# Half of the last values moved ahead of the passage, a second home for one chunk's query features, and a router product in two halves

## The chip, the cores and the metric

The program runs on all 8 cores of one Trainium2 chip. Each core works on one half (2048 tokens) of one of the four sequences, with no exchange between cores. The metric is the device time of one execution, which is that of the slowest core: 658.19 us (median of 3 runs, 655.69 to 658.66) before the change.

## The reference

A layer of linear attention is followed by a selected feed-forward network. Cut to what matters:

```python
def _feature_map(x, gamma, beta):            # per head, 16 values
    xn = (x - mean) * rsqrt(var + 1e-5) * gamma + beta
    return outer(xn, xn).reshape(256) * 16 ** -0.5
q, k = x @ Wq.T, x @ Wk.T                    # 16 heads of 16
v = x @ Wv.T                                 # 16 heads of 64
qf, kf = _feature_map(q), _feature_map(k)
# chunk by chunk, causal:
att = where(mask, qf @ kf.T, 0)
o = att @ v + qf @ state ;  state = state + kf.T @ v
z = (qf * cumsum(kf)).sum(-1)
x1 = layernorm(x + (o / (z + 1e-10)) @ Wo.T)
# router: the last token of the sequence picks one of 8 experts
sel = argmax(softmax(gelu(x1[:, -1] @ Wp1 + bp1) @ Wp2 + bp2))
h = gelu(x1 @ W1[sel] + b1[sel])
y = layernorm(x1 + 0.3 * ((h @ W2[sel] + b2[sel]) @ Wo2 + bo))
```

## The kernel before, in words

Tokens go in chunks of 128. A core holds 16 chunks of its own half (numbered 0 to 15) and also reads the 16 of the other half, since the state of the attention runs over the whole sequence. The kernel is written for each engine as one program by hand, and semaphores with constant targets tie the five programs together, so the order in the source is the order on the engine.

**Stage one** (to about 201 us) goes over 32 chunks, first the other half, then the own one. TensorE projects keys and queries (`qk`, L396) and values (`values`, L431), and adds each chunk's keys times values to the state in PSUM (`state`, L446 and L449). ScalarE copies the values out (L773) and, for own chunks, the state before the chunk as `pre` (`prefix`, L801 and L802). VectorE normalises (L1036 to L1058) and forms key features in one of two buffers `kf[0]` and `kf[1]` (`key_features`, L1065 to L1078). The last chunk (number 31, the own chunk 15) has its value projection left out of this loop.

**The passage** (about 201 to 238 us) ends stage one and begins stage two in one stretch. Besides the first attention outputs it holds the work left from chunk 31: its values (`last_values`, L625, two halves w = 0 and 1 in the two banks of `p01`, each 8 matmuls of 512 columns, with copies on ScalarE at L902), its keys' contribution to the state (`last_state`, on TensorE L638 to L647 and on VectorE L1171 and L1175), the total state `STOT` for the router (`total`, L1180 and L1182), and two small products of it (`router_out`, L611 and L613).

**Stage two** (to about 375 us) takes the own chunks i = 0 to 15. For each, TensorE turns keys and queries (`kq`, L490 to L493) and query features (`qfT`, L500), multiplies scores (`scores`, L510), forms the output in two halves (`output`, L529 to L540), turns it (`oT`, L548) and multiplies by Wo (`wo`, L558). ScalarE copies turned tiles out and squares scores (L840 to L865). GpSimd masks the scores (L251). VectorE divides by z (`divide`, L1190 to L1194), adds the residual (`residual`, L1204), and makes the query features of a later chunk (`query_small`, L1104, L1065, L1071; `query_features`, L1078). Query features live in `qf[i]`: chunk 0 in the residual tile `xr`, all later ones alternately in the key buffers, so that chunk 2 has `kf[1]`, which also holds the key features of chunk 31. All turned tiles and the router's products share two PSUM banks in the order of the list `T_ORDER`.

The router's steps are spread over i = 0 to 4. Its second one (`rt` 2, L582) multiplies the last token's output by Wo as 64 matmuls of one column, between `scores` and the second half of `wo`; VectorE's answer to it is `router(2)` (L1228, L1230), which stands ahead of `query_small(5)` and the next `residual` in VectorE's program. The router's last step must be done before the selected weights can be gathered.

**Stage three** (from about 368 us) is the selected network in four blocks of 512 tokens: L714, L739, L751, all dense matmuls. SyncE loads the residual rows `xr` (L360), three buffers in turn.

Of the kernel before, what the change touches and what calls it, by code (L numbers as in the profile page):

```python
# [20 lines left out]
NO = 16  # L21
# [65 lines left out]
def build_nc():  # L87
# [13 lines left out]
    with ExitStack() as stack:  # L101
# [48 lines left out]

        qf = [XR[:, 0:2048].bitcast(BF16)[:, 0:2176]] + [kf[(i + 1) % 2] for i in range(1, NO)]
        xb = [FQ[:, 0:4096].bitcast(F32)[:, 1024 * i:1024 * (i + 1)] for i in range(2)]
# [172 lines left out]
        def _(eng):  # L325
# [24 lines left out]
            for i in range(NO):  # L350
                if i == 2:

                    eng.wait_ge(s["t_ps"], T_AT["rt", 0] + 1)
                if i == 6:

                    eng.wait_ge(s["t_ps"], T_AT["rt", 5] + 1)
                    eng.dma_start(BO, d["bo"].broadcast_to([128, D])).then_inc(s["m0"], 16)
                if i >= 3:
                    eng.wait_ge(s["x1"], i - 2)
                eng.dma_start(xr[i % 3], d["xres"][128 * i:128 * (i + 1), :]).then_inc(s["xr%d" % (i % 3)], 16)  # L360
                if i == 9:

                    eng.wait_ge(s["t_ps"], T_AT["rt", 1] + 1)
                    transposes(0)
# [23 lines left out]
        def _(eng):  # L388
# [163 lines left out]
            def wo(i, w):  # L552
# [7 lines left out]
                if w == 1:  # L560
                    ins.then_inc(s["p_ps"], 1)

            def router(n):

# [13 lines left out]
                elif n == 2:  # L578
                    eng.wait_ge(s["t"], T_AT["rt", 1] + 1)
                    for m in range(8):  # L580
                        for k in range(8):
                            ins = eng.matmul(t[:, m:m + 1], WO[:, 1024 * k + 128 * m:1024 * k + 128 * (m + 1)],  # L582
                                             rtb[:, 32 + k:33 + k], start=(k == 0), stop=(k == 7))
                elif n == 3:
                    eng.wait_ge(s["rt1"], 1)
                    ins = eng.matmul(t[:, 0:1], onesf, rtf[:, 16:17], start=True, stop=True)
                elif n == 4:
                    eng.wait_ge(s["rt2"], 1)
                    ins = eng.matmul(t[:, 0:1], onesf, rtf[:, 34:35], start=True, stop=True)
                elif n == 5:  # L590
                    eng.wait_ge(s["rt3"], 1)
                    for k in range(8):
                        ins = eng.matmul(t[:, 0:1], WP1[:, 128 * k:128 * (k + 1)], rtf[:, 40 + k:41 + k],
                                         start=(k == 0), stop=(k == 7))
                else:
                    eng.wait_ge(s["t"], T_AT["rt", 5] + 1)
                    ins = eng.matmul(t[:, 0:8], rtf[:, 64:192], CF[:, C_WP2:C_WP2 + 8], start=True, stop=True)
# [22 lines left out]
            def last_values(w):  # L620
                if w == 0:
                    eng.wait_ge(s["p"], 1)
                x = xt[(2 * NO - 1) % NX]
                for k in range(8):
                    ins = eng.matmul(p01[:, 512 * w:512 * (w + 1)], x[:, 128 * k:128 * (k + 1)],  # L625
                                     wv3[:, k, 512 * w:512 * (w + 1)], start=(k == 0), stop=(k == 7))
                ins.then_inc(s["v_ps"], 1)
# [26 lines left out]
            qfT(0, 0)  # L654
            eng.wait_ge(s["cr"], 2 * NO)
            scores(0, 0)
            scores(0, 1)
            state(2 * NO - 2)
            qfT(0, 1)
            scores(0, 2)  # L660
            scores(0, 3)
            router(0)
            eng.wait_ge(s["cr"], 2 * NO + 1)
            eng.wait_ge(s["wo"], 16)
            for i in range(NO):
# [7 lines left out]
                if i == 0:  # L673
                    last_values(0)
                    last_values(1)
# [21 lines left out]
                if i > 0:  # L697
                    wo(i - 1, 1)
                if i + 1 < NO:
                    qfT(i + 1, 1)  # L700
# [57 lines left out]
        def _(eng):  # L758
# [140 lines left out]
            def last_values(w):  # L899
                eng.wait_ge(s["v_ps"], 4 * NO - 1 + w)  # L900
                v3 = vx[NO - 1].rearrange("p (h c) -> p h c", c=VW)
                eng.copy(v3[:, 8 * w:8 * (w + 1), 0:64],  # L902
                         p01[:, 512 * w:512 * (w + 1)].rearrange("p (h c) -> p h c", c=64)).then_inc(s["v"], 1)

            prefix(NO - 2)
            kq(0)
            qfT(0, 0)
            scores(0, 0)
            scores(0, 1)
            prefix(NO - 1)  # L910
            qfT(0, 1)
# [4 lines left out]
            for i in range(NO):  # L916
                if i < 2:
                    kq(i + 1)
                if i == 0:
                    last_values(0)  # L920
                    last_values(1)
# [61 lines left out]
        def _(eng):  # L983
# [123 lines left out]

            def query_small(i):
                if i != 1:
                    query_wrap(i)  # L1110
                small_features(qf[i][:, 2048:2176], qx[i % 2]).then_inc(s["qf8"], 1)

            def query_features(i):
                if i >= 2:
                    eng.wait_ge(s["t_ps"], T_AT["qfT", 2 * (i - 2) + 1] + 1)
# [141 lines left out]
            for i in range(NO):  # L1257
# [7 lines left out]
                if i == 0:  # L1265
                    query_features(1)
                    last_state()
                    query_small(2)
                    total()
                if i == 1:  # L1270
                    divide(pb(6), 1, olast[:, 0:512], 6)
                if i >= 3:
                    rstd1(i - 3)
                if i + 2 < NO:
                    query_features(i + 2)
# [11 lines left out]
                if i == 4:  # L1287
                    router(6)
                if i + 3 < NO:
                    query_small(i + 3)  # L1290
# [122 lines left out]
```

## Time and profile before

| | |
|---|---|
| median of 3 runs | 658.19 us (655.69 to 658.66) |
| profiled execution | 659.49 us |
| its span on the slowest core (core 0) | 657.7 us |
| spans of the eight cores | 650.6 to 657.7 us |
| mean granted TensorE clock, cores | 0.967 to 0.975 |
| TensorE busy | 605.5 us (92%) |
| VectorE, ScalarE, GpSimd busy | 330.5, 305.5, 152.1 us |

The span runs from the first to the last instruction; 1.8 us of the execution lie around it. A granted clock of 1.00 is 2.4 GHz and 0.50 is 1.2 GHz. TensorE's busy share includes what it does at half clock, so a high share does not say that nothing is lost.

### The profile page before, as it was taken

Reading aid. Unit: us, or ns where it says so; the run is one execution under the profiler, and the core shown is the slowest. Engines: PE = TensorE matmul, PEld = TensorE weight load, DVE = VectorE, ACT = ScalarE, POOL = GpSimd, SP = SyncE. Lnnn points to the kernel's source line nnn. Section 1 sums busy time; section 2 is a strip of 40 time slices with the busy share of each in tenths; the row PEclk is TensorE's granted clock in tenths of the full one; section 3 lists DMA queues with packets and bytes.
Section 4 is the critical chain, followed back from the end, with each engine's and each line's share of the span. In section 5 each row is a group of like instructions: output and inputs, shape, how many; then the busy total and the mean of one; then the engine's idle time right before and its main releaser. Section 6 shows DMA issues by size and latency. Waiting matters only on the chain.

```text
span 657.7 us, 12605 instructions; the slowest of 8 cores (650.6 to 657.7 us)
## 1 busy us (share of the span) xinstructions
PE 605.5 (92%) x4283; PEld 312.4 (47%) x4283; DVE 330.5 (50%) x756; ACT 305.5 (46%) x485; POOL 152.1 (23%) x210
## 2 busy tenths in 40 slices
PE   0799999999997799799998999999999999999994
PEld 0355555554554456465555444444444444444442
DVE  5188886898887656668886410061004300350016
ACT  0233333656657556678887255125313531353133
POOL 4001010421113222456565403131002200130000
PEclk9999999999998889899999899999999999999998
DMA  8953376323200301199966793010301111020003
GB/s 140 155 122 50 50 117 109 46 37 49 34 1 1 129 2 34 44 190 178 190 116 132 120 159 65 1 58 40 65 1 64 65 25 40 33 96 1 1 0 159
DMA packets 33293, 48.03 MB, mean 73 GB/s; under 512 B 19648, under 2 KB 19664, under 8 KB 32848
## 3 DMA queue, kind: packets, MB, share of 16 engines
q0 software_dynamic: 9136, 23.09, 22.9%
q1 hardware_dynamic: 24096, 24.15, 12.9%
q8 instruction: 36, 0.59, 0.4%
q14 instruction: 25, 0.20, 0.1%
HBM read 57.71 MB, written 8.39 MB: 101 GB/s over the span
## 4 chain that ended last, share of the span: by engine, by line
PE 77%; DVE 6%; ACT 5%; issue 4%; DVEq 4%; DMA 3%; POOL 0%; ACTq 0%; another core or an unknown queue 0%; POOLq 0%
PE p L714 17%; PE p L739 17%; PE p L431 12%; PE p L751 8%; PE p L558 6%; PE p L396 6%; DMA wproj<-xo 3%; PE p L446 2%; ACT qfT L846 2%; ACT att L859 2%; DVEq L1045 1%; PE p L500 1%; PE p L529 1%; PE p L540 1%; PE p L548 1%
## 5 line engine op out<-in xcount | busy, mean ns | idle before, releaser
L714 PE MATMUL p<-x1T,wproj 128*128 128x512 bf16 x512 | 111.7, 379 | 1.0 <-ACT wo_h L957 1.0
L739 PE MATMUL p<-wo_h,pre 128*128 128x512 bf16 x512 | 111.2, 379 | 0.0
L1319 DVE SCALAR_TENSOR_TENSOR xr<-p,feat 128x1024 f32<-128x1024 f32 x8 | 9.8, 1224 | 190.9 <-PE p L751 190.9
L431 PE MATMUL p<-wproj 128*128 128x512 bf16 x464 | 104.9, 379 | 0.0
L714 PEld LDWEIGHTS p<-x1T,wproj 128*128 128x128 bf16 x512 | 49.9, 98 | 62.0 <-issue 2.3
L739 PEld LDWEIGHTS p<-wo_h,pre 128*128 128x128 bf16 x512 | 50.2, 98 | 60.3
L431 PEld LDWEIGHTS p<-wproj 128*128 128x128 bf16 x464 | 45.4, 98 | 52.0
L957 ACT ACTIVATE wo_h<-p,cf 128x512 bf16<-128x512 f32 x64 | 42.7, 687 | 48.0 <-PE p L714 47.9
L966 ACT ACTIVATE xn<-p,cf 128x512 bf16<-128x512 f32 x32 | 22.0, 686 | 83.8 <-PE p L739 83.8
L1078 DVE TENSOR_TENSOR feat<-xn 128x2048 bf16<-128x2048 bf16 x47 | 60.6, 1290 | 0.4 <-issue 0.3
L773 ACT CAST vx<-p 128x512 bf16<-128x512 f32 x62 | 36.4, 590 | 46.4 <-PE p L431 46.4
L251 POOL TENSOR_SCALAR_AFFINE_SELECT att<-att 128x512 bf16<-128x512 bf16 x64 | 39.1, 636 | 74.1 <-ACT att L859 74.0
L751 PE MATMUL p<-xn 128*128 128x512 bf16 x256 | 55.9, 379 | 0.0
L322 POOL TENSOR_TENSOR feat<-vx,wproj 128x1024 f32<-128x1024 bf16 x8 | 17.1, 2141 | 166.4 <-DVE st L1337 136.1
L396 PE MATMUL p<-wproj 128*128 128x256 bf16 (+1 forms) x256 | 47.8, 331 | 1.7 <-DVE att L1046 1.7
L751 PEld LDWEIGHTS p<-xn 128*128 128x128 bf16 x256 | 25.0, 98 | 30.3
L846 ACT COPY qfT<-p 128x1024 bf16<-128x1024 bf16 x32 | 32.7, 1023 | 8.4 <-PE p L500 8.2
L859 ACT ACTIVATE att<-p 128x512 bf16<-128x512 f32 x64 | 35.3, 614 | 1.4 <-PE p L510 0.9
L558 PE MATMUL p<-wo_h,oT 128*128 128x512 bf16 x128 | 34.5, 420 | 0.0
L979 ACT ACTIVATE qfT<-xr,st 128x1024 f32<-128x1024 f32 (+1 forms) x16 | 19.4, 1214 | 30.6 <-DVE st L1304 30.6
L396 PEld LDWEIGHTS p<-wproj 128*128 128x128 bf16 x256 | 23.1, 99 | 19.0 <-issue 2.6
L558 PE MATMUL p<-wo_h,xn 128*128 128x512 bf16 x128 | 30.1, 379 | 0.0
(200 smaller groups left out, 790.0 us busy)
## 6 DMA issues: line engine op xcount, KB each, us to landing
xr<-xres SPq DMA_DIRECT2D x16, 512.0 KB
out<-qfT SPq DMA_DIRECT2D x15, 512.0 KB, 2.6
wproj<-xo POOLq DMA_DIRECT2D x16, 256.0 KB, 4.7
wproj<-xw POOLq DMA_DIRECT2D x16, 256.0 KB, 3.8
wproj<-wv POOLq DMA_DIRECT2D x4, 512.0 KB, 18.7
wo_h<-wo POOLq DMA_DIRECT2D x1, 2048.0 KB, 18.1
xn<-wo POOLq DMA_DIRECT2D x2, 1024.0 KB, 16.7
pre<-wk SPq DMA_DIRECT2D x4, 256.0 KB, 4.8
```

Of the source, the lines that this page charges most:

```text
L251: eng.affine_select(a4, a4, pattern=[[0, 4], [1, 128]], compare_op=ALU.is_ge, fill=0.0, base=0, channel_multiplier=-1).then_inc(s["mask"], 1)
L396: ins = eng.matmul(qkb[n % 2][:, c0:512], x[:, 128 * k:128 * (k + 1)], wqk3[:, k, c0:512], start=(k == 0), stop=(k == 7))
L431: ins = eng.matmul(vb[n % 3], x[:, 128 * k:128 * (k + 1)], wv3[:, k, 512 * w:512 * (w + 1)], start=(k == 0), stop=(k == 7))
L558: ins = eng.matmul(pb(n)[:, 512 * w:512 * (w + 1)], OT[i % 2][:, 128 * k:128 * (k + 1)], WO[:, 1024 * k + 512 * w:1024 * k + 512 * (w + 1) ...
L714: ins = eng.matmul(g, W1E[:, 2048 * k + 128 * ft:2048 * k + 128 * (ft + 1)], x1t3[:, k, :], start=(k == 0), stop=(k == 7))
L739: ins = eng.matmul(g, W2E[:, 1024 * f + 128 * dt:1024 * f + 128 * (dt + 1)], HSB[:, 512 * f:512 * (f + 1)], start=(f == 0), stop=(f == 15))
L751: ins = eng.matmul(pb(n)[:, 512 * w:512 * (w + 1)], RT[:, 512 * k + 128 * tc:512 * k + 128 * (tc + 1)], WO2[:, 1024 * k + 512 * w:1024 * k ...
L773: eng.copy(v3[:, 8 * w:8 * (w + 1), 0:64], vb[n % 3].rearrange("p (h c) -> p h c", c=64)).then_inc(s["v"], 1)
L846: eng.copy(QFT[:, 2048 * (i % 2) + 1024 * half:2048 * (i % 2) + 1024 * (half + 1)], t).then_inc(s["t"], 1)
L859: eng.activation(att[i % 2][:, 512 * u:512 * (u + 1)], sb[n % 2], AF.Square, scale=0.25).then_inc(s["s"], 1)
L957: eng.activation(HSB[:, 512 * ft:512 * (ft + 1)], g, AF.Gelu, bias=CF[:, C_B1 + ft:C_B1 + ft + 1]).then_inc(s["g"], 1)
L1078: return eng.tensor_tensor(dst.rearrange("p (h d i) -> p h d i", d=8, i=16), window(x, 0, [[24, 16], [0, 8], [1, 16]]), window(x, 0, [[24, ...
```

## The change

Four edits, all between 200 and 250 us of the program.

1. `state(30)` and `prefix(15)` move ahead of the first scores on TensorE and ScalarE.
2. `last_values(0)` moves from behind `output(0, 1)` to between the first two scores, and writes into the upper half of `p23`, since `p01` still holds the state there. Its copy on ScalarE stands between the squares of the same two scores. `last_values(1)` stays, now in the lower bank of `p01`.
3. Chunk 2's query features live in the free part of `xr` (columns 1088 to 2176) instead of `kf[1]`. VectorE makes them ahead of its part of `last_state`. In return the loads of residual rows 1 and 2 wait until `qfT(2, 1)` has been read.
4. The 64 one-column matmuls of the router's step 2 become 32 ahead of `wo(1, 1)` and 32 behind it. Their completion is signalled after the second 32.

```diff
-        qf = [XR[:, 0:2048].bitcast(BF16)[:, 0:2176]] + [kf[(i + 1) % 2] for i in range(1, NO)]
+        qf = [XR[:, 0:2048].bitcast(BF16)[:, 0:2176]] + [kf[0], XR[:, 1088:2176].bitcast(BF16)] + [kf[i % 2] for i in range(3, NO)]
...
-                if i == 2:
-                    eng.wait_ge(s["t_ps"], T_AT["rt", 0] + 1)
+                if i == 1:
+                    eng.wait_ge(s["t_ps"], T_AT["qfT", 5] + 1)
...
+            def project_last(t, half):
+                for m in range(4 * half, 4 * half + 4):
+                    for k in range(8):
+                        ins = eng.matmul(t[:, m:m + 1], WO[:, 1024 * k + 128 * m:1024 * k + 128 * (m + 1)],
+                                         rtb[:, 32 + k:33 + k], start=(k == 0), stop=(k == 7))
+                if half == 1:
+                    ins.then_inc(s["t_ps"], 1)
...
             def last_values(w):
                 if w == 0:
+                    eng.wait_ge(s["cr"], 2 * NO + 1)
+                else:
                     eng.wait_ge(s["p"], 1)
...
-                    ins = eng.matmul(p01[:, 512 * w:512 * (w + 1)], x[:, 128 * k:128 * (k + 1)],
+                    ins = eng.matmul((p23[:, 512:1024], p01[:, 0:512])[w], x[:, 128 * k:128 * (k + 1)],
...
+                if i == 2:
+                    project_last(tb[T_AT["rt", 2] % 2], 1)
...
             def query_features(i):
-                if i >= 2:
+                if i >= 3:
                     eng.wait_ge(s["t_ps"], T_AT["qfT", 2 * (i - 2) + 1] + 1)
...
                 if i == 0:
                     query_features(1)
+                    query_small(2)
+                    query_features(2)
                     last_state()
-                    query_small(2)
+                    query_small(3)
                     total()
```

TensorE's order at the start of the passage, before. L510 are scores, L446 and L449 are `state(30)`, L500 is `qfT`:

```order
L500 MATMUL p<-ident,xr 128x128 [waits s_qf]
L500 MATMUL p<-ident,xr 128x128 x7
L510 MATMUL p<-kq 128x256 [waits s_cr,s_t]
L510 MATMUL p<-kq 128x256 x3
L446 MATMUL p<-vx,feat 128x65 [waits s_kf,s_v,s_pre]
L446 MATMUL p<-vx,feat 128x65 x15
L449 MATMUL p<-vx,feat 32x260 x4
L500 MATMUL p<-ident,xr 128x128 [waits s_t,s_qf]
```

The same place after. L634 is `last_values(0)`:

```order
L500 MATMUL p<-ident,xr 128x128 x7
L446 MATMUL p<-vx,feat 128x65 [waits s_kf,s_v,s_pre]
L446 MATMUL p<-vx,feat 128x65 x15
L449 MATMUL p<-vx,feat 32x260 x4
L510 MATMUL p<-kq 128x256 [waits s_t]
L510 MATMUL p<-kq 128x256
L634 MATMUL p<-wproj 128x512 [waits s_cr]
L634 MATMUL p<-wproj 128x512 x7
L510 MATMUL p<-kq 128x256 x2
L500 MATMUL p<-ident,xr 128x128 [waits s_t,s_qf]
```

The state matmuls now stand where TensorE waited for the copy that the scores need, and eight wide matmuls stand between the first scores.

VectorE's order around its part of `last_state`, before. L1171 and L1175 are `last_state`, L1104, L1065 and L1071 `query_small`, L1180 and L1182 `total`, L1078 `query_features`, L1190 a `divide`:

```order
L1078 TENSOR_TENSOR feat<-xn 128x2048
L1171 TENSOR_TENSOR x1T<-x1T,p 128x910 [waits s_p_ps]
L1175 TENSOR_TENSOR x1T<-x1T,p 128x390 [waits s_p_ps]
L1104 COPY xn<-xn 128x16x16 [waits s_t_ps]
L1065 COPY xn<-xn 128x16x8
L1071 TENSOR_TENSOR feat<-xn 128x4x16 x2
L1180 TENSOR_SCALAR x1T<-x1T,cf 128x1300
L1182 TENSOR_TENSOR x1T<-x1T,cf 128x260
L1078 TENSOR_TENSOR feat<-xn 128x2048 [waits s_t_ps]
```

The same place after, where L1183 and L1187 are `last_state`, L1114, L1075 and L1081 `query_small` and L1088 `query_features`:

```order
L1088 TENSOR_TENSOR feat<-xn 128x2048
L1114 COPY xn<-xn 128x16x16 [waits s_t_ps]
L1075 COPY xn<-xn 128x16x8
L1081 TENSOR_TENSOR xr<-xn 128x4x16 x2
L1088 TENSOR_TENSOR xr<-xn 128x2048
L1183 TENSOR_TENSOR x1T<-x1T,p 128x910 [waits s_p_ps]
L1187 TENSOR_TENSOR x1T<-x1T,p 128x390 [waits s_p_ps]
L1114 COPY xn<-xn 128x16x16 [waits s_t_ps]
L1075 COPY xn<-xn 128x16x8
L1081 TENSOR_TENSOR feat<-xn 128x4x16 x2
L1192 TENSOR_SCALAR x1T<-x1T,cf 128x1300
```

Chunk 2's whole feature work has moved from behind `last_state` to ahead of it, and chunk 3's small features from behind `total` to ahead of it.

TensorE's order at the router's step 2, the lines taken out (-) and put in (+). L582 and L567 are the one-column matmuls, L558 is `wo(1, 1)`, L586 and L593 the router's step 3:

```order
-L582 MATMUL p<-rtb,wo_h 128x1 [waits s_t]
-L582 MATMUL p<-rtb,wo_h 128x1 x63
+L567 MATMUL p<-rtb,wo_h 128x1 [waits s_t]
+L567 MATMUL p<-rtb,wo_h 128x1 x31
 L558 MATMUL p<-wo_h,xn 128x512 x8
-L500 MATMUL p<-ident,feat 128x128 [waits s_t,s_qf]
-L500 MATMUL p<-ident,feat 128x128 x7
-L586 MATMUL p<-rtf,cf 128x1 [waits s_t,s_rt1]
+L567 MATMUL p<-rtb,wo_h 128x1 x32
+L500 MATMUL p<-ident,feat 128x128 [waits s_t,s_qf]
+L500 MATMUL p<-ident,feat 128x128 x7
+L593 MATMUL p<-rtf,cf 128x1 [waits s_t,s_rt1]
```

The second 32 stand behind the wide matmuls of `wo`. VectorE's program is the same there, and its `router(2)` waits for all 64.

## Rows read from the trace of the kernel before

**Rows 1.** The page, part 2: granted TensorE clock in 40 slices of the span

```profile
PEclk9999999999998889899999899999999999999998
```

**Rows 2.** Waits of TensorE, 196 to 240 us: in total, times, longest

```profile
PE p L490 <- DVE feat L1071: 2.9, 2, 1.9
PE p L529 <- DVE x1T L1160: 2.2, 1, 2.2
PE p L529 <- DVE x1T L1171: 0.7, 1, 0.7
```

**Rows 3.** Timeline of TensorE: start, length, what, count, idle before and its releaser

```profile
204.05 0.40 PE L510 MATMUL p<-kq 32*128 32x256 bf16 x4 [1.39 <-ACT kq L840]
...
208.89 0.60 PE L529 MATMUL p<-pre,qfT 128*128 128x65 bf16 x8 [2.15 <-DVE x1T L1160]
...
212.25 5.16 PE L625 MATMUL p<-wproj 128*128 128x512 bf16 x16
...
219.68 0.61 PE L638 MATMUL p<-vx,feat 128*128 128x65 bf16 x14
...
221.86 0.42 PE L529 MATMUL p<-pre,qfT 128*128 128x65 bf16 x8 [0.73 <-DVE x1T L1171]
...
227.10 0.37 PE L490 MATMUL p<-ident,xn 128*128 128x128 bf16 x2 [1.90 <-DVE feat L1071]
...
229.70 1.03 PE L548 MATMUL p<-ident,osb 128*128 128x128 bf16 x8
...
233.28 4.88 PE L558 MATMUL p<-wo_h,oT 128*128 128x512 bf16 x16
...
238.82 0.43 PE L529 MATMUL p<-pre,qfT 128*128 128x65 bf16 x8
```

**Rows 4.** Timeline of ScalarE, the squares of scores and the last prefix

```profile
204.68 1.12 ACT L859 ACTIVATE att<-p 128x512 bf16<-128x512 f32 x2
205.65 1.07 ACT L801 ACTIVATE pre<-p,cf 128x910 bf16<-128x910 f32 x1
```

**Rows 5.** Timeline of VectorE from the first divide to the fourth

```profile
210.48 0.17 DVE L1190 TENSOR_SCALAR tmp<-p 128x8 f32<-128x8 f32 x1 [1.14 <-PE p L540]
...
215.00 1.29 DVE L1078 TENSOR_TENSOR feat<-xn 128x2048 bf16<-128x2048 bf16 x1
220.40 1.10 DVE L1171 TENSOR_TENSOR x1T<-x1T,p 128x910 f32<-128x910 f32 x1 [4.10 <-PE p L638]
...
224.69 1.29 DVE L1078 TENSOR_TENSOR feat<-xn 128x2048 bf16<-128x2048 bf16 x1
...
228.54 0.69 DVE L1194 TENSOR_TENSOR osb<-p,tmp 128x512 bf16<-128x512 f32 x1
```

**Rows 6.** Stretches: length, busy (count) of PE, PEld, DVE, ACT, POOL; granted clock, DMA, GB/s

```profile
225.00:228.00 3.00, 1.10 (x16) 0.81 (x14) 2.56 (x8) 0.42 (x1) 0.00 (x0) 0.60 0.02 7
231.00:234.00 3.00, 3.00 (x22) 1.26 (x20) 1.74 (x5) 2.90 (x4) 0.34 (x1) 0.50 0.03 8
```

**Rows 7.** Timeline of TensorE around the router's step 2

```profile
245.14 1.74 PE L582 MATMUL p<-rtb,wo_h 128*128 128x1 bf16 x64 [0.64 <-ACT oT L865]
246.74 1.89 PE L558 MATMUL p<-wo_h,xn 128*128 128x512 bf16 x8
...
250.46 0.42 PE L529 MATMUL p<-pre,qfT 128*128 128x65 bf16 x8
```

**Rows 8.** Timeline of VectorE, the router's answer and the residual of chunk 1

```profile
247.24 0.43 DVE L1228 TENSOR_TENSOR rtf<-rtf,cf 128x8 f32<-128x8 f32 x1 [1.79 <-ACT rtf L887]
...
248.99 1.22 DVE L1204 TENSOR_TENSOR xr<-xr,p 128x1024 f32<-128x1024 f32 x1
```

**Rows 9.** Timeline of TensorE on core 7, the same `wo` as in rows 7

```profile
245.26 3.14 PE L558 MATMUL p<-wo_h,xn 128*128 128x512 bf16 x8
```

**Rows 10.** Timeline of SyncE's queue, residual loads

```profile
217.90 61.11 SPq L360 DMA_DIRECT2D xr<-xres  x6
```

**Rows 11.** Timeline of TensorE, the start of the second product of stage three

```profile
400.23 27.79 PE L739 MATMUL p<-wo_h,pre 128*128 128x512 bf16 x128
```

More of the change, by code:

```diff
@@ L579, in router @@
                     eng.wait_ge(s["t"], T_AT["rt", 1] + 1)
[L580 to L583, printed above, removed]
+                    project_last(t, 0)
+                    return
                 elif n == 3:
@@ L654, in _ @@
             qfT(0, 0)
-            eng.wait_ge(s["cr"], 2 * NO)
+            state(2 * NO - 2)
             scores(0, 0)
+            last_values(0)
             scores(0, 1)
-            state(2 * NO - 2)
             qfT(0, 1)
@@ L662, in _ @@
             router(0)
-            eng.wait_ge(s["cr"], 2 * NO + 1)
+            eng.wait_ge(s["v"], 4 * NO - 1)
             eng.wait_ge(s["wo"], 16)
@@ L673, in _ @@
                 if i == 0:
-                    last_values(0)
                     last_values(1)
@@ L902, in last_values @@
                 eng.copy(v3[:, 8 * w:8 * (w + 1), 0:64],
-                         p01[:, 512 * w:512 * (w + 1)].rearrange("p (h c) -> p h c", c=64)).then_inc(s["v"], 1)
+                         (p23[:, 512:1024], p01[:, 0:512])[w].rearrange("p (h c) -> p h c", c=64)).then_inc(s["v"], 1)
             prefix(NO - 2)
@@ L907, in _ @@
             qfT(0, 0)
+            prefix(NO - 1)
             scores(0, 0)
+            last_values(0)
             scores(0, 1)
-            prefix(NO - 1)
             qfT(0, 1)
@@ L919, in _ @@
                 if i == 0:
-                    last_values(0)
                     last_values(1)
@@ L1108, in query_small @@
             def query_small(i):
+                if i == 2:
+                    eng.wait_ge(s["t_ps"], T_AT["rt", 0] + 1)
                 if i != 1:
@@ L1273, in _ @@
                     rstd1(i - 3)
-                if i + 2 < NO:
+                if 0 < i < NO - 2:
                     query_features(i + 2)
@@ L1288, in _ @@
                     router(6)
-                if i + 3 < NO:
+                if 0 < i < NO - 3:
                     query_small(i + 3)
```

## The prediction, made before the changed kernel had run

> **What bounds the kernel now.** I read the clock row of the page first. The granted clock is full outside the start, two places a little after a third of the span and small dents later [rows 1]. So stage one and stage three run at 2.4 GHz with TensorE as the bound, and the change touches neither. The dent in slices 12 to 14 is the passage, 200 to 240 us, and there I read the waits of TensorE. Four of its waits, 2.2, 1.9, 1.0 (2.9 less 1.9) and 0.7 us, are for VectorE [rows 2], and a fifth, 1.39 us, is for a copy by ScalarE [rows 3]. In the timeline the reader is to see what follows such waits: an output half's first row takes 0.60 us at 208.89 and 0.42 at 221.86, and the clock is 0.50 from 231 to 234, right behind a stretch in which TensorE was busy 1.10 of 3 us [rows 3, 6]. The waits are thus paid twice, once as idle time and once as half clock behind them.
>
> Who holds the passage? VectorE's timeline says it: from the first divide at 210.48 to the end of the fourth (228.54 + 0.69 = 229.23) it has 18.75 us, of which only 4.10 in one piece are idle, for `last_state` on TensorE [rows 5]. TensorE's `oT(1)` starts at 229.70, 0.47 behind that fourth divide [rows 3]. So the path is: values of chunk 31, its state on TensorE, then VectorE all the way to `oT(1)`, then dense-enough work on TensorE at half clock up to `output(2, 0)` at 238.82 [rows 3].
>
> The sum is made against the profiled execution: span 657.7 us, 659.49 with the 1.8 around it. It lies 1.3 above the median of 658.19, and I take the gain off the median.
>
> **Part by part.**
>
> *State ahead of the first scores.* The state's matmuls go where TensorE waits 1.39 us for the copy that the scores need [rows 3]. On ScalarE the squares were 204.68 to 205.80 and `prefix(15)` followed at 205.65 [rows 4]; now the prefix is first and takes the start near 204.7, so it ends 0.95 us earlier, and VectorE's sum that releases `output(0, 0)` as well. But the squares come behind it. The fourth score on TensorE waits for the second square, which stands behind the prefix and now also behind the copy of `last_values(0)`: 204.7 + 1.6 (prefix) + 0.6 (square) + 0.5 (copy) + 0.6 (square) = 208.0. Then come that score and 17 one-column matmuls (17/64 of 1.74 us, 0.5 [rows 7]), and `output(0, 0)` starts near 208.7 against 208.89. So the earlier prefix is almost wholly eaten: of 0 to 0.95 us I take 0.1 to 0.2. What it does do is fill idle time ahead of 208.9, so TensorE's clock may still be full there; then the first divide comes at 209.85 instead of 210.48, 0.63 earlier (the 1.59 us from the output's start to the divide, times 0.42/0.60 for the clock [rows 3, 5], is 1.1).
>
> *Half of the last values ahead.* Eight matmuls of 512 columns take 1.89 us at full clock [rows 7]. They sit in idle time now. The 16 took 5.16 us from 212.25 [rows 3]; the 8 left start near 211.1 and end near 213.0 at full clock, or near 214.9 at half. `last_state` on TensorE then waits no longer for values but for VectorE: `oT(0)` for the second divide, `qfT(1, 0)` for chunk 1's features, which VectorE ended at 215.00 + 1.29 = 216.29 [rows 5], now near 215.7. `last_state` starts near 216.6 and its first part is done near 217.3, against 219.68 + 0.61 [rows 3].
>
> *Own home for chunk 2's features.* Two steps of VectorE, small features (at most 1.3 us: 248.99 − 247.24 less the answer's 0.43 [rows 8]) and main features (1.29 [rows 5]), leave the path behind `last_state` for the 4.10 us in which it idled. They end near 218.1, later than TensorE's first part at 217.3, so VectorE has no idle time left. From first to fourth divide it now needs 18.75 − 4.10 = 14.65 us of the same work; from 209.85 that ends at 224.5 against 229.23. **Term one: 4.7 us earlier at `oT(1)`.** The bounds are 4.1 (if the start does not come earlier) and 5.1 (if small waits go too). The waits of 1.0 and 1.9 us for `kq(2)` and `kq(3)` [rows 2, 3] fall away; new ones take their place, all for VectorE: about 1.0 each ahead of `oT(0)`, `qfT(1, 0)`, `output(1, 0)` and the first `router_out`, and 0.6 ahead of `oT(1)`.
>
> *Clock behind the passage.* From `oT(1)` at 229.70 to `output(2, 0)` at 238.82 are 9.12 us [rows 3], most at half clock. At full clock the 16 `wo` matmuls take about 3.6 (2 × 1.89 less the overlap [rows 7]) instead of 4.88 [rows 3], and the other 4.24 us between half of that and 0.42/0.60 of it, say 2.5. **Term two: 3.0 us if the clock holds, 0 if it is as low as before.** Which, depends on the new waits, of some 4.6 us over 11, in pieces of 1.0, against 1.10 busy of 3 us before the old fall [rows 6]. I take half, 1.5 us: one fall, early in the passage, and recovery before `wo(0, 0)`. The turns weigh here. The trace has turns, scores and 65-column matmuls between all these waits, and the clock was low with TensorE busy 3.00 of 3 us in such work [rows 6]. The Trainium skill says of transposes that full clock does not engage for them, as they do not count as busy in the same way (TensorE: Matmul & The Clock Gate, "Part 4: PE-mode transpose"). By that rule the passage stays at half clock however the waits move, and term two would be 0; by this trace it need not, since the same work further on, at 238.82, runs at full clock [rows 3]. It is a rival below.
>
> *Residual rows.* Loads 1 and 2 move from near 217.9 [rows 10] to behind `qfT(2, 1)`, near 231 to 234. `residual(1)` was at 248.99 [rows 8], 5 to 8 us less now; that leaves about 9 us for 1 MB, so I cost it at nothing. If a load took longer, VectorE would stand still for the difference. Load 3, queued behind them, waits for the first norm anyway.
>
> *Router's matmuls in two halves.* The 64 took 1.74 us from 245.14, `wo(1, 1)` began at 246.74, and VectorE's answer ran at 247.24, after an idle 1.79; then small features and `residual(1)` at 248.99, and `output(3, 1)` at 250.46 had waited for that residual [rows 7, 8]. Now the second half ends after `wo`, at the old 248.6 or so (all in old times). The answer moves to 248.97, 1.73 later, and with it, in VectorE's order, the features and the residual: 250.7 to 251.9. `output(3, 1)` starts at 252.05 against 250.46. TensorE has nothing else, and waits about 0.65 for the router's sum and 0.9 for the residual. **Term three: 1.6 us lost.** From the other side: on core 7 the `wo` right behind the 64 takes 3.14 us instead of 1.89 [rows 7, 9], a fall of the clock that core 0 doesn't have. Where the split avoids it, it gives 1.25 and more back. The term lies between a loss of 1.6 + 1.25 = 2.9 (a new fall behind the new waits) and 0. I take 1.6.
>
> **Sum.** 4.7 + 1.5 − 1.6 = 4.6 us. Later stages pass it on: stage two behind is paced by TensorE and ScalarE with small waits, gathers are issued in the order of i and so move along, and the second product of stage three began with no wait for its weights at 400.23 [rows 11]. Median: 658.19 − 4.6 = 653.6 us.
>
> **Rivals.**
> - *The clock holds throughout.* 4.7 + 3.0 − 1.6 = 6.1, up to 8 if the slowest core had also lost at the router's step: 650.2 to 652.1. For it: the longest wait shrinks from 2.15 to about 1. Against: there are five of them.
> - *The clock stays low and falls again at the split.* Term two is 0, as in the 231 to 234 row [rows 6], and term three is at its end: 4.7 + 0 − 2.9 = 1.8, so 656.4. With the loss of 1.6 alone it would be 655.1. The slowest of eight cores sets the time, and it is the one with the unluckiest falls, which speaks for this. The Trainium skill's rule on transposes, named above, points the same way.
> - *Slower.* One mechanism: the wait for the residual at `output(3, 1)`. If the clock falls there and stays at 0.50 for a stretch like that of the old passage (about 10 us, from the 225 to 228 row to the end of `wo` [rows 3, 6]), that costs 5 on top of 1.6. It beats the 4.7 from a low stretch of 6 us on, and at 10 us the kernel is 1.9 slower, 660.1. Against: dense `wo` follows within 2 us.
> - *The gain does not arrive.* A wait further on (the router's last step, the gathers) takes it: 658. Rows 11 speak against it.
>
> **Numbers.** Forecast (gain 3.0 to 6.0, 652.2 to 655.2) 0.45; clock holds 0.20; low and again low, 0.22; slower 0.07; gain lost 0.06. Change is told from no change at 0.5%, which is 3.3 us, or 654.9. Faster: nine tenths of 0.45 and all of 0.20, 0.60. Within: 0.05 + 0.22 + 0.05 = 0.32. Slower 0.08 (a little of the last case with it). Range 650.3 to 657.8: it leaves out the slower case and a little at the low end; the likeliest one's own is 652.2 to 655.2.
>
> **What would show it.** Right: VectorE has under 0.5 us idle ahead of `last_state`'s sum, `oT(1)` starts near 225 and `output(2, 0)` near 232; the router's answer runs about 1.7 us further behind its first matmul, and `output(3, 1)` waits for the residual by about 1 us. Wrong: `oT(1)` later than 227 (term one), a clock of 1.00 or of 0.50 all through 214 to 232 (term two), no wait at `output(3, 1)` (term three), or a first wait on a residual load.

## The result, and the profile after

Over 20 runs each the changed kernel has a median of 656.12 us (652.17 to 658.08) and the kernel before 658.42. The ratio is 0.9961, 95% interval 0.9945 to 0.9977: 2.6 us less. A second set of runs gave 0.9954 (0.9934 to 0.9975). So it is faster by more than the measurement is uncertain, and by less than the 0.5% that the prediction took as its bound of a change. Ratios and means, here and below, leave out the runs that a slower state of the chip disturbed: none of the changed kernel's 20 and two of the 20 of before, whose median without them is 658.14.

| | before | after |
|---|---|---|
| span of the slowest core, profiled execution | 657.7 | 651.6 |
| mean span of the eight cores, profiled execution | 654.4 | 649.6 |
| time of the profiled execution | 659.49 | 653.41 |
| mean granted clock of the cores | 0.967 to 0.975 | 0.977 to 0.985 |

The clock row of the page, to be read beside [rows 1], and the spans of the cores:

```profile
PEclk9999999999999898898999999999999999999998
core 2: 647.7 us, clock 0.983
core 7: 651.6 us, clock 0.980
```

Counted from 1, slices 13, 14, 15 and 17 were dented before and 14, 16, 17 and 19 are now (a slice is 16.3 us). Of the passage only slice 14 still shows a dent; the dents behind it have moved rather than gone. (The prediction's slices 12 to 14 are these 13 to 15, counted from 0.)

TensorE's timeline on core 7, the slowest, in the passage and at the router's step 2, answers to [rows 3, 7]. Columns are start, length, what, count, and the idle time before with its releaser. L634 is `last_values`, L567 the one-column matmuls.

```profile
206.45 0.42 PE L529 MATMUL p<-pre,qfT 128*128 128x65 bf16 x8
...
208.91 1.89 PE L634 MATMUL p<-wproj 128*128 128x512 bf16 x8 [0.24 <-DVE osb L1206]
...
212.14 0.61 PE L548 MATMUL p<-ident,osb 128*128 128x128 bf16 x8 [1.01 <-DVE osb L1206]
213.52 0.61 PE L500 MATMUL p<-ident,feat 128*128 128x128 bf16 x8 [0.78 <-DVE feat L1088]
...
217.45 0.42 PE L529 MATMUL p<-pre,qfT 128*128 128x65 bf16 x8 [1.59 <-ACT qfT L856]
...
222.53 0.71 PE L548 MATMUL p<-ident,osb 128*128 128x128 bf16 x8 [0.47 <-DVE osb L1206]
...
225.80 5.54 PE L558 MATMUL p<-wo_h,oT 128*128 128x512 bf16 x16
...
232.00 0.43 PE L529 MATMUL p<-pre,qfT 128*128 128x65 bf16 x8
...
239.13 1.89 PE L558 MATMUL p<-wo_h,xn 128*128 128x512 bf16 x8
240.85 0.94 PE L567 MATMUL p<-rtb,wo_h 128*128 128x1 bf16 x32
...
242.70 0.35 PE L593 MATMUL p<-rtf,cf 128*128 128x1 f32 x2 [0.44 <-DVE rtf L1242]
...
245.10 0.42 PE L529 MATMUL p<-pre,qfT 128*128 128x65 bf16 x8 [0.75 <-DVE xr L1216]
```

The reader is to see four things. The eight `last_values` matmuls left take 1.89 us, where 16 took 5.16 on core 0. From `output(0, 0)` to `oT(1)` are 16.08 us, against 20.81 in [rows 3]. The `wo` behind the passage takes 5.54 us, most of it at half clock again. And `output(3, 1)` waits 0.75 us for `residual(1)`, where it had waited for nothing [rows 7].

The row at 217.45, `output(1, 0)`, names a copy of ScalarE that started at 216.10 and is that of the next half. What this output needs besides is VectorE's sum L1183, which ended at 217.09; cores 1 and 4, with waits of 0.84 and 0.91 us at the same place, name that sum.

VectorE on the same core, beside [rows 5, 8]:

```profile
214.79 1.28 DVE L1088 TENSOR_TENSOR xr<-xn 128x2048 bf16<-128x2048 bf16 x1
215.99 1.10 DVE L1183 TENSOR_TENSOR x1T<-x1T,p 128x910 f32<-128x910 f32 x1
...
242.15 0.17 DVE L1240 TENSOR_TENSOR rtf<-rtf,cf 128x8 f32<-128x8 f32 x1 [3.52 <-ACT rtf L897]
...
243.63 1.22 DVE L1216 TENSOR_TENSOR xr<-xr,p 128x1024 f32<-128x1024 f32 x1
```

The 4.10 us of idle time ahead of the sum of `last_state` are gone altogether. They are those of core 0; over the eight cores of before the idle time there was 2.6 to 4.2 us, 3.5 in the mean, and now it is nothing on each. VectorE now idles 3.52 us ahead of the router's answer instead of 1.79.

**Where the time came from.** I cut every core's timeline at the same instructions and took the mean of the eight cores of each profiled execution, in us:

| stretch | before | after |
|---|---|---|
| first `kq` to `output(0, 0)` | 7.4 | 7.0 |
| `output(0, 0)` to `oT(1)` | 20.1 | 16.1 |
| `oT(1)` to `output(2, 0)` | 9.7 | 8.0 |
| `output(2, 0)` to `output(3, 1)` (router's step 2) | 12.4 | 13.1 |
| `output(3, 1)` to stage three | 116.2 | 116.7 |
| stage three to the end | 288.7 | 288.4 |

The work ahead of the first `kq`, which the change does not touch, took 0.4 us longer in the execution of after; with it the rows make the 4.8 us between the two mean spans.

The third stretch has two outcomes after the change: 6.4 to 6.5 us on four cores, 9.3 to 9.6 on the other four. Core 3's windows and timeline show the good one (columns as in [rows 6]):

```profile
219.00:222.00 3.00, 2.38 (x35) 1.93 (x35) 2.62 (x9) 0.84 (x2) 0.81 (x3) 0.75 0.00 0
222.00:225.00 3.00, 3.00 (x36) 1.99 (x35) 2.21 (x8) 1.84 (x4) 0.00 (x0) 0.68 0.00 0
225.00:228.00 3.00, 3.00 (x34) 1.71 (x32) 2.54 (x7) 2.73 (x4) 1.22 (x2) 1.00 0.03 8
```

```profile
225.17 0.61 PE L500 MATMUL p<-ident,xr 128*128 128x128 bf16 x8
...
226.87 3.63 PE L558 MATMUL p<-wo_h,oT 128*128 128x512 bf16 x16
```

The clock fell on this core too, but came back ahead of `wo`, which then took 3.63 us. On core 7 it fell later, relative to the work, and came back only within `wo`. It is so on all eight: the four cores with 6.4 to 6.5 us have full clock when `wo` begins, the other four half clock. Core 7:

```profile
219.00:222.00 3.00, 2.40 (x34) 1.47 (x31) 2.46 (x8) 2.68 (x4) 0.26 (x1) 1.00 0.00 0
222.00:225.00 3.00, 2.53 (x26) 1.73 (x25) 2.53 (x5) 1.48 (x3) 0.96 (x2) 0.65 0.01 3
225.00:228.00 3.00, 3.00 (x12) 1.10 (x12) 1.75 (x8) 1.54 (x3) 1.78 (x4) 0.50 0.02 5
```

### The profile page after: what moved, and what is told of

The parts are those of the page before. It is cut to its first block, busy times and chain, and to the rows that moved or that the text cites. A ratio compares the mean times of both kernels' runs of the same rounds, so it can differ in the third digit from the quotient of the medians.

```text
span 651.6 us, 12605 instructions; the slowest of 8 cores (647.7 to 651.6 us)
## 1 busy us (share of the span) xinstructions
PE 603.7 (93%) x4283; PEld 310.6 (48%) x4283; DVE 331.5 (51%) x756; ACT 305.3 (47%) x485; POOL 152.4 (23%) x210
## 4 chain that ended last, share of the span: by engine, by line
PE 75%; DVE 6%; ACT 5%; DMA 4%; issue 4%; DVEq 4%; POOL 0%; ACTq 0%; SPq 0%; POOLq 0%
PE p L724 17%; PE p L749 17%; PE p L431 12%; PE p L761 8%; PE p L396 6%; PE p L558 6%; DMA wproj<-xo 2%; PE p L446 2%; DMA xr<-xres 2%; ACT qfT L856 2%; DVEq L1055 1%; ACT att L869 1%; PE p L529 1%; PE p L500 1%; PE p L540 1%
## 5 line engine op out<-in xcount | busy, mean ns | idle before, releaser
L1088 DVE TENSOR_TENSOR feat<-xn 128x2048 bf16<-128x2048 bf16 x46 | 59.4, 1291 | 0.4 <-issue 0.3
L558 PE MATMUL p<-wo_h,oT 128*128 128x512 bf16 x128 | 35.1, 426 | 0.0
L558 PE MATMUL p<-wo_h,xn 128*128 128x512 bf16 x128 | 33.1, 406 | 0.0
L396 PEld LDWEIGHTS p<-wproj 128*128 128x128 bf16 x256 | 23.1, 99 | 18.9 <-issue 2.6
## 6 DMA issues: line engine op xcount, KB each, us to landing
wproj<-wv POOLq DMA_DIRECT2D x4, 512.0 KB, 16.3
```

Source lines behind the costliest of these rows:

```text
L396: ins = eng.matmul(qkb[n % 2][:, c0:512], x[:, 128 * k:128 * (k + 1)], wqk3[:, k, c0:512], start=(k == 0), stop=(k == 7))
L558: ins = eng.matmul(pb(n)[:, 512 * w:512 * (w + 1)], OT[i % 2][:, 128 * k:128 * (k + 1)], WO[:, 1024 * k + 512 * w:1024 * k + 512 * (w + 1) ...
L1088: return eng.tensor_tensor(dst.rearrange("p (h d i) -> p h d i", d=8, i=16), window(x, 0, [[24, 16], [0, 8], [1, 16]]), window(x, 0, [[24, ...
```

## The experiments

All kernels compute the whole of the reference. Each was timed in 5 rounds beside the kernel before on the same chip. Because the time is that of the slowest of eight cores, whose clocks fall at different moments, I also give the mean span of the eight cores, averaged over the runs; its standard error is 0.1 to 0.5 us. The kernel before had 652.9 or 653.0 in each of the three sets.

| kernel | ratio of times (95%) | mean span | slowest core, mean over runs |
|---|---|---|---|
| before, three sets | 1 | 652.9, 653.0, 652.9 | 655.4, 656.4, 656.0 |
| changed kernel, again (e5) | 0.9954 (0.9934 to 0.9975) | 649.0 | 652.6 |
| e1, split undone | 0.9934 (0.9915 to 0.9954) | 647.5 | 651.0 |
| e2, edit 3 alone | 0.9965 (0.9942 to 0.9989) | 650.0 | 653.7 |
| e3, edits 1 and 2 alone | 0.9958 (0.9944 to 0.9973) | 649.5 | 653.0 |
| e4, split alone | 1.0056 (1.0038 to 1.0074) | 654.0 | 658.9 |
| e6, all 64 behind `wo` | 0.9964 (0.9949 to 0.9978) | 649.9 | 653.6 |
| e7, change with small features first | 0.9934 (0.9917 to 0.9950) | 647.9 | 651.5 |
| e8, split undone, answers behind residuals | 0.9911 (0.9880 to 0.9943) | 644.8 | 649.6 |
| e9, the same again | 0.9895 (0.9878 to 0.9913) | 645.3 | 648.7 |
| e10, the same with the split | 0.9877 (0.9856 to 0.9899) | 644.9 | 648.0 |
| e11, e1 with edit 1 undone | 0.9963 (0.9946 to 0.9980) | 649.0 | 652.8 |

### The split undone (e1)

```diff
                     project_last(t, 0)
+                    project_last(t, 1)
                     return
...
-                if i == 2:
-                    project_last(tb[T_AT["rt", 2] % 2], 1)
```

> The changed kernel with its edit 4 undone: the 64 one-column matmuls stand in one piece ahead of wo(1, 1) again. Theory (the split sits on VectorE's order: its answer, the next small features and residual(1) come 1.7 us later, and output(3, 1) waits for them): without it the wait of 0.4 us at the router's step 3 and the one of 0.75 us at output(3, 1) go, and a core gains about 1.2 us on the changed kernel where its clock stays up: 1.2 us less in the mean span of the eight cores. Rival A (the split pays by the clock): the fall behind the 64 comes back on half of the cores at 1.25 us each, and the two are equal within 0.5 us. Rival B: the split costs nothing, since TensorE would wait for ScalarE anyway: no change of the waits.

Measured: mean span 647.5, which is 1.5 below the changed kernel's 649.0 (e5) and 2.0 below the 649.5 of its 20 runs. Both waits are gone, and the theory's size is about right, but not its place. The stretch of the router's step 2 took 13.0 to 13.3 us on seven of its eight cores and 11.6 on one: the fall behind the 64 matmuls had come back, as rival A said, and on more cores; yet the two kernels are not equal, as it also said. On core 7:

```profile
238.16 1.74 PE L567 MATMUL p<-rtb,wo_h 128*128 128x1 bf16 x64 [0.64 <-ACT oT L874]
239.76 3.49 PE L558 MATMUL p<-wo_h,xn 128*128 128x512 bf16 x8
```

`wo` takes 3.49 us here and 1.89 with the split. What the split won there it lost behind: from `output(3, 1)` to stage three a core of e1 needed 114.5 us in the mean, a core of the changed kernel 116.7 in its first profiled execution and 115.6 in e5's. TensorE's idle time there is the same, 11.5 us in e1 and 11.3 in both of the others; its time at half clock is 6.8 us against 12.2 and 10.0. All eight cores of the changed kernel had a fall between 240 and 262 us, four at the two new waits and four some 10 us behind them (in e5's execution six of eight had one); in e1 a second fall came there on five. In this kernel the split puts the fall off, and the waits stay as its price.

### Edit 3 alone (e2)

```diff
+        qf = [...] + [kf[0], XR[:, 1088:2176].bitcast(BF16)] + [kf[i % 2] for i in range(3, NO)]
...
                     query_features(1)
+                    query_small(2)
+                    query_features(2)
                     last_state()
```

> The kernel before with edit 3 alone: chunk 2's query features in the residual tile and ahead of last_state on VectorE, loads of residual rows 1 and 2 later. Theory (VectorE's chain from first to fourth divide sets oT(1), and 4.1 us of it were idle): the features go into the idle time, 2.2 us of it fill, oT(1) comes 2.2 us earlier relative to the first divide, kq(2) no longer waits; mean span of the cores 2 to 2.5 us below before. Rival (TensorE's own work at half clock holds the passage): oT(1) moves by under 1 us and the mean span by under 1 us.

Measured: 2.9 us below before in the mean span, a little more than expected. VectorE's idle time ahead of its sum of `last_state` is 0.5 to 2.0 us, core by core, against 2.6 to 4.2 before; on core 4:

```profile
217.10 1.28 DVE L1078 TENSOR_TENSOR xr<-xn 128x2048 bf16<-128x2048 bf16 x1
218.87 1.10 DVE L1173 TENSOR_TENSOR x1T<-x1T,p 128x910 f32<-128x910 f32 x1 [0.48 <-PE p L638]
```

From `output(0, 0)` to `oT(1)` a core needed 17.8 us against 20.1: 2.3, as the chain on VectorE says. The rival is out.

### Edits 1 and 2 alone (e3)

```diff
-            eng.wait_ge(s["cr"], 2 * NO)
+            state(2 * NO - 2)
             scores(0, 0)
+            last_values(0)
             scores(0, 1)
-            state(2 * NO - 2)
...
```

> The kernel before with edits 1 and 2 alone: state(30) and prefix(15) ahead of the first scores, last_values(0) between them. Theory (as above): last_state on TensorE starts 3 us earlier relative to the first divide, VectorE's idle time ahead of its sum shrinks from 4.1 to about 1.3 us, oT(1) comes 2.5 to 3 us earlier, and the first fall of the clock (at 208 us) does not happen on most cores: mean span 2.5 to 3.5 us below before. Rival (the clock at the start of the passage is the whole of it and VectorE's chain is not): the idle time stays above 3 us.

Measured: 3.3 us below before. The idle time fell to 1.74 us on five cores and 2.69 on three, not as far as to the 1.3 expected, and the stretch to `oT(1)` to 17.7 us, 2.4 less. On core 0:

```profile
217.41 1.10 DVE L1172 TENSOR_TENSOR x1T<-x1T,p 128x910 f32<-128x910 f32 x1 [1.74 <-PE p L640]
```

The first fall of the clock, which began at 200 to 209 us on all eight cores of before, did not come ahead of 212 on any core here. But the later one stayed: `oT(1)` to `output(2, 0)` is 9.7 us, the same as before. Only edit 3 shortened that stretch (8.5 in e2). The two together gave 5.4 (e1), not 2.9 + 3.3 = 6.2, since the idle time on VectorE can be used up only once: up to `oT(1)` they give 2.3 and 2.4 us alone and 4.0 together.

### The split alone (e4)

```diff
+                    project_last(t, 0)
+                    return
...
+                if i == 2:
+                    project_last(tb[T_AT["rt", 2] % 2], 1)
```

> The kernel before with edit 4 alone, the router's 64 one-column matmuls in two halves around wo(1, 1). Theory (VectorE's order): output(3, 1) waits about 0.8 us for residual(1) and the router's step 3 about 0.4 us, so a core whose clock did not fall there loses 1.2 us, one where it fell (five of eight in the profile of before) loses about nothing: mean span 0 to 1.2 us above before. Rival (the split is a gain by the clock): mean span 0.5 us or more below before.

Measured: 1.1 us above before in the mean span, and 1.0056 in time, 3.5 us on the slowest core. The stretch took 13.10 us (13.09 to 13.11) on every core, where before it took 11.64 on four cores and 13.2 on the four whose clock fell there (the expectation has five, which was a miscount). On core 5:

```profile
249.28 0.35 PE L593 MATMUL p<-rtf,cf 128*128 128x1 f32 x2 [0.44 <-DVE rtf L1239]
...
251.68 0.55 PE L529 MATMUL p<-pre,qfT 128*128 128x65 bf16 x7 [0.61 <-DVE xr L1213]
```

So the split costs 1.46 us on a core that had been lucky and nothing on one that had not. The rival is out. That the slowest core lost over three times the mean goes with a further fall: on five of the eight cores it came at 246 to 251 us, at the new waits or right behind them.

### The changed kernel again (e5), and all 64 behind `wo` (e6)

> The changed kernel itself, on the chip of the three runs beside it. It is there for the mean over the eight cores' spans beside the slowest one's. Theory (each core's passage has two outcomes 3 us apart, with and without a fall of the clock behind oT(1), so the slowest of eight gains less than the mean): mean span 3.4 us or more below before, slowest core 2 to 3 below, and the distance from mean to slowest 3.5 us or more against 2.5 of before. Rival (the cores all gain alike): both differences equal within 0.5 us.

Measured: mean span 4.0 us below before and slowest core 3.8 below. The distance from mean to slowest was 3.7 us against 3.4 of before in that set. Mean and slowest core gained alike, so here the rival held. In its other 20 runs that distance was 4.3, and 2.5 and 3.1 in the other two sets of before, so it varies from set to set; that the change widens it is not shown.

```diff
                 if i == 2:
+                    project_last(tb[T_AT["rt", 2] % 2], 0)
                     project_last(tb[T_AT["rt", 2] % 2], 1)
```

> The changed kernel with all 64 one-column matmuls of the router's step 2 behind wo(1, 1), not 32 ahead and 32 behind. Theory (what costs is when the last of the 64 ends, since VectorE's answer and residual(1) wait for it): from output(2, 0) to output(3, 1) 13.1 us as in the changed kernel, waits of 0.4 and 0.75 us at the same places, time equal within 0.5 us. Rival (it is the cutting in two that acts, by the clock): the stretch or the falls of the clock behind it differ, by 1 us or more in the mean span.

Measured: stretch 13.10 us on every core, time 0.9964 against 0.9954. The waits stand at the same places; that for the residual is 0.74 us on three cores and less on those where the clock had fallen ahead of it. What costs in place is when the last of the 64 ends; where the others stand does not matter. On core 0:

```profile
239.75 1.74 PE L567 MATMUL p<-rtb,wo_h 128*128 128x1 bf16 x64
242.40 0.35 PE L592 MATMUL p<-rtf,cf 128*128 128x1 f32 x2 [0.44 <-DVE rtf L1242]
...
244.80 0.60 PE L529 MATMUL p<-pre,qfT 128*128 128x65 bf16 x8 [0.52 <-DVE xr L1216]
```

The mean span was 0.9 to 1.0 above e5's, with a standard error of 0.4, near the rival's 1 us: in falls that began between 240 and 262 us a core of its profiled execution spent 8.1 us at half clock in the mean, against 4.3 in e5. So with 64 small matmuls and two waits in a row the clock was low for longer here. Whether it is by the matmuls or by the waits is open.

### Small features ahead of the router's answer (e7)

```diff
+                if i == 2:
+                    query_small(i + 3)
                 if i in (2, 3):
                     router(2 * i - 2)
```

> The changed kernel with one edit on VectorE: query_small(5) stands ahead of the router's answer router(2), where VectorE idles for 3.5 us. Theory (the split costs by VectorE's order): residual(1) comes 0.8 us earlier, the wait of 0.75 us at output(3, 1) goes, the stretch from output(2, 0) to output(3, 1) falls from 13.1 to 12.3 us on every core, mean span 0.8 us below the changed kernel's. Rival (the wait at output(3, 1) is for something else, or the clock takes it back): the mean span moves by under 0.3 us.

Measured: the stretch took 12.29 us on six cores and 12.44 on two, and the mean span fell to 647.9, 1.1 below e5. The wait at `output(3, 1)` is gone; core 1:

```profile
244.50 0.35 PE L593 MATMUL p<-rtf,cf 128*128 128x1 f32 x2 [0.44 <-DVE rtf L1242]
...
246.24 0.62 PE L529 MATMUL p<-pre,qfT 128*128 128x65 bf16 x8
```

This settles what the split costs in place: it is VectorE's order. One edit that touches neither TensorE's program nor the clock directly gives back 0.8 us of the 1.46.

### The router's last answer behind the residual (e8, again in e9, with the split in e10)

The same pattern stands at i = 4, larger: in the changed kernel VectorE waits 4.28 us for ScalarE's copy of the router's last product, and `residual(3)` stands behind it. On core 7:

```profile
269.71 0.42 PE L529 MATMUL p<-pre,qfT 128*128 128x65 bf16 x8 [3.09 <-DVE xr L1216]
266.33 0.17 DVE L1259 TENSOR_TENSOR rtf<-rtf,cf 128x8 f32<-128x8 f32 x1 [4.28 <-ACT rtf L907]
267.00:270.00 3.00, 0.28 (x8) 0.32 (x8) 2.56 (x11) 1.13 (x3) 1.78 (x7) 1.00 0.01 3
270.00:273.00 3.00, 3.00 (x27) 1.71 (x24) 2.38 (x7) 1.22 (x2) 2.56 (x4) 0.61 0.07 5
```

```diff
                 if i >= 2:
                     residual(i - 2)
+                if i == 5:
+                    router(6)
...
+                if 0 < i < NO - 3:
+                    query_small(i + 3)
                 if i in (2, 3):
                     router(2 * i - 2)
-                if i == 4:
-                    router(6)
-                if 0 < i < NO - 3:
-                    query_small(i + 3)
```

> The changed kernel with the 64 in one piece (as in e1) and two edits on VectorE: the router's last answer router(6) stands behind residual(3) and not ahead of query_small(7) and residual(3), and the small features of i = 2 and 3 ahead of the router's answers. Theory (an answer of the router that waits for ScalarE holds the residual behind it on VectorE, and TensorE's output waits for the residual: 3.1 us at output(5, 1), with a fall of the clock behind it on every core): that wait shrinks from 3.1 us to under 1, most cores have no fall of the clock at 267 to 276 us, mean span 2.5 to 4 us below e1's, time 3 us below it. Rival (ScalarE's two table loads hold TensorE anyway): the wait stays at 2.5 us or more, with ScalarE's copy of the turned features as its releaser.

Measured: mean span 644.8, which is 2.6 below e1. In time it is less than the 3 us expected: 0.9911 against e1's 0.9934 is 1.5 us. On no core did a fall of the clock begin between 262 and 285 us, where on all eight one did before the change and after it. The wait is 0.66 us, for ScalarE's copy of the features (core 1):

```profile
270.04 0.42 PE L529 MATMUL p<-pre,qfT 128*128 128x65 bf16 x8 [0.66 <-ACT qfT L855]
267.00:270.00 3.00, 2.37 (x34) 1.50 (x32) 1.83 (x5) 2.97 (x6) 1.65 (x4) 1.00 0.00 0
270.00:273.00 3.00, 2.72 (x32) 1.71 (x33) 2.31 (x9) 1.78 (x3) 2.03 (x7) 1.00 0.00 0
```

Of the 2.6 us, 1.8 lie behind `output(3, 1)`, where the wait was. The rest is the stretch of the router's step 2: the fall behind the 64 matmuls came on three cores here and on seven of e1, and on six of e9 below, so that part is not shown to come of the edits. The two edits on VectorE were not run apart in this kernel.

> The kernel of e8 once more, on the chip of the two runs beside it: 64 one-column matmuls in one piece, the router's last answer behind residual(3), small features of i = 2 and 3 ahead of the router's answers. Expected as measured there: mean span 8 us below before, time 0.989 to 0.993 of before.

Measured: 645.3, ratio 0.9895, which is 2.2 below e1. Then the split on top:

> The same with the split of the router's step 2 kept (all four edits of the change, plus the two on VectorE). Theory (with the small features ahead of the answer the split still ends the last of the 64 behind wo, and TensorE waits 0.4 us at the router's step 3, while a fall of the clock is only put off): stretch output(2, 0) to output(3, 1) 12.3 us on every core, against a mix of 11.6 and 13.1 in the unsplit kernel, so mean span within 0.7 us of e9. Rival (the split wins by the clock once VectorE's order is mended): mean span 1 us or more below e9.

Measured: 644.9 against 645.3, with the stretch at 12.28 to 12.30 on seven cores and 12.42 on one. With a standard error of 0.4 us the split neither wins nor loses once VectorE's order is mended. e9 and e10 beat both the kernel before and the changed one, by the ratios of 0.9895 and 0.9877.

### Edit 1 undone (e11)

```diff
-            state(2 * NO - 2)
+            eng.wait_ge(s["cr"], 2 * NO)
             scores(0, 0)
             last_values(0)
             scores(0, 1)
+            state(2 * NO - 2)
```

and `prefix(NO - 1)` behind the squares on ScalarE.

> The kernel of e1 (edits 1 to 3, no split) with edit 1 undone: state(30) and prefix(15) stand behind the first two scores again, last_values(0) stays between the scores. Theory (the state ahead fills a wait and brings the prefix forward, which the longer chain on ScalarE then eats): prefix(15) ends later by 1.5 us, since the copy of the values and the squares are ahead of it, VectorE's sum and output(0, 0) come about 1 us later, mean span 0.5 to 1.2 us above e1's 647.5. Rival (edit 1 does nothing, as the prediction's 0.1 to 0.2 us nearly says): mean span within 0.4 us of e1's.

Measured: 649.0, 1.5 above e1 and more than the 0.5 to 1.2 expected. On core 5:

```profile
207.97 1.16 DVE L1172 SCALAR_TENSOR_TENSOR x1T<-x1T,cf,p 128x910 f32<-128x910 f32 x1 [3.82 <-ACT pre L812]
209.58 0.42 PE L529 MATMUL p<-pre,qfT 128*128 128x65 bf16 x8 [2.33 <-DVE x1T L1172]
```

From the first `kq` (200.43) to `output(0, 0)` are 9.15 us on this core, 9.07 to 10.79 on the eight and 9.5 in the mean, against 7.0 with edit 1 and 7.4 before. So edit 1 is no ornament: without it, edit 2 loses 2.1 us at the start of the passage. The output came 2.5 us later than in e1, not 1 as expected; about 2 us of it came back up to `output(3, 1)`, where fewer of its cores had half clock in `wo`.

## Why the prediction was right, and where it was not

The time lies in the range and on the side forecast, but the gain is 2.6 to 3.0 us and not 4.6. The median of 656.12 us is outside the likeliest case's own 652.2 to 655.2, and "faster" by more than 0.5%, to which the prediction gave 0.60, did not come. Point by point:

**The path and term one.** VectorE was the path: its idle time went to nothing on every core, and the waits of `kq(2)` and `kq(3)` left. The new waits stand where they were put, of 1.01, 0.78, 1.59, 0.53 and 0.47 us on core 7 for foretold 1.0, 1.0, 1.0, 1.0 and 0.6, together 4.4 for 4.6. Term one was 4.7 us at `oT(1)`. Counted from the first `kq`, core 0 gained 5.0 (28.04 to 23.07) and the mean core 4.3 (27.5 to 23.1), so the term held within its bounds of 4.1 to 5.1. It is a little large for the mean core because it was taken from core 0, where VectorE idled 4.10 us and not 3.5, and where the 16 `last_values` took 5.16 us at mostly half clock; on core 7 they took 3.79.

**The start.** 0.4 us against 0.1 to 0.2. The 0.1 to 0.2 was for both orders together, and e11 shows how they are made up: edit 2 costs 2.1, edit 1 gives 2.5.

**Term two.** 1.5 us forecast, 1.75 in the profiled execution's mean: near, and for the reason given, that the clock would come back in time on some cores. It is not half of a gain on each core but about 3 on half of them. And that execution was a lucky one: over the eight profiled executions of kernels with edits 1 to 3 (the changed kernel, e1 and e5 to e10) the stretch has a mean of 8.5 us, 1.2 less than before, with 17 of 64 cores at 6.4 to 6.5. So half of the 3.0 was somewhat too much. The Trainium skill's rule that full clock does not engage for transposes (TensorE: Matmul & The Clock Gate, "Part 4: PE-mode transpose") does not describe these runs: eight turns take 0.61 us where the granted clock is 1.00, also between the waits of the passage, as in core 3's row at 225.17 above, and 1.03 at half clock, as at 229.70 in [rows 3]. Whether turns help to bring the clock up is not shown.

**Term three.** 1.6 us lost, measured 1.46 in place on a core with full clock, and e7 shows the mechanism by taking 0.8 of it back. The waits are 0.44 and 0.75 us where I said 0.65 and 0.9. **As a term for eight cores it was mis-sized.** Four of eight cores had fallen there before, and I had one of them in [rows 9], but took the loss of core 0 whole. In the mean it is 0.7 in place, and e1 adds what I took at nothing: a fall comes behind the split, which the sum had only in its bound of 2.9. All of the split costs 1.1 by e4 and 1.5 to 2.0 by e1. That 1.6 lies among these is luck.

**From a core to the time.** This is where most of the miss lies. In the two profiled executions the mean core gains 4.3 + 1.75 - 0.7 = 5.4 us up to `output(3, 1)`, and the mean spans are 4.8 apart, which would have made 4.6 look exact. Over all runs the mean gain is 3.4 to 4.0 (649.5 and 649.0 against 652.9 and 653.0), since the one execution of before that I had was 1.5 us above that kernel's own mean (654.4 against 652.9). The prediction took the gain off the median, but made it up from that execution and from its slowest core. By the ratios the time of the slowest core gained 2.6 and 3.0; why it is less than the mean core's is not shown.

**Rivals.** "Low and again low" (656.4, at 0.22) describes half of the cores, and its time came out nearest to 656.12. Its reason was the slowest core, which is what is timed. Core 0 took the course that this rival names without a further fall: 5.0 gained at `oT(1)`, nothing in term two, 1.5 lost at the router's step 2. The slower case was not met, but e4, the split by itself, is 3.5 us slower by just its mechanism, a wait for the residual and a fall at it or behind it. No wait for the residual loads appeared.

## What to carry to other kernels

On an engine that works in order, an answer that waits for a third engine must not stand ahead of work that the bounding engine needs: here two such moves on VectorE together gave 2.2 to 2.6 us of mean span, more than the split cost, and removed a stretch of half clock on every core. Moving low-work matmuls about only put off a fall of the clock here, as it added a wait. And a term that depends on the clock is to be read on all cores, with its outcomes counted, before it is taken off the time of the slowest.

## What the runs showed of the hardware

The clock can fall with only short waits before it: on core 7 no wait of TensorE in the passage is longer than 1.59 us, and the granted clock still went from 1.00 to 0.65 at 222 to 225, behind a stretch in which TensorE was busy 2.40 of 3 us. Core 3 had its fall at 219 to 222 and the clock back at 225. Whether the clock is back when `wo` begins goes with 6.4 to 6.5 or 9.3 to 9.6 us for the same work on all eight cores. Where the wait of 3.1 us at `output(5, 1)` became one of 0.66, in e8 to e10, no fall began between 262 and 285 us on any of the 24 cores profiled.
